# A four-batch attention and mixture-of-experts layer: its front written out batch by batch, SiLU as one operation, the next batch's scans inside the present one

## The chip, the cores and the metric

The kernel runs on one core of one Trainium2 chip. The metric is the device time of one launch in microseconds, and lower is better. Engines are named as in the profile: PE is the matrix engine (PEld its weight loads), DVE the vector engine, ACT the scalar engine, POOL GpSimd, SP the engine that only issues DMAs.

## The reference, cut to what matters

The input is 4 sequences ("batches" below) of 256 tokens with 256 channels. Two layers follow each other; both add to the residual.

```python
# attention-like half
z = bi_wkv(x, f, f, w, u, cond)             # two-way decay scans over the tokens, then sigmoid(x) * num / den
alpha = exp(-8 * softplus(lam) * sigmoid(z @ Wg.T + bg))
xbeta = sqrt(1 - alpha**2 + 1e-6) * sigmoid(z @ Wi.T + bi) * z
x = x + linear_scan(alpha, xbeta)           # h[t] = alpha[t] * h[t-1] + xbeta[t]
# feed-forward half
y = bi_wkv(x, f, f, w2, u2, cond)           # same keys f, other decays and bonus
s = sigmoid(y @ Wr.T)                       # router: best 2 of 8 experts, weights normalized
out = sum of 2 chosen experts: (silu(y @ wg.T) * (y @ wu.T)) @ wd.T
    + sum of 2 shared experts: (silu(y @ sg.T) * (y @ su.T)) @ sd.T
x = x + out
```

`bi_wkv` needs, per batch, four scans of 512 values per partition: forward and reverse, for `exp(k) * v` and for `exp(k)`. Its denominator is inverted, and the quotient is gated with a sigmoid.

## The kernel before, in words

Everything is held transposed: channels on partitions (two chunks of 128), tokens along the free axis. There are two stages.

The **front** (0 to about 155 us) treats the four batches one after another. For batch n, DVE computes the first `bi_wkv` (layer L = 0), whose result is `Z1` (L734). PE multiplies `Z1` with the two gate matrices (`project`, L980). ACT turns these into the decay `AL` and the factor `BT` (`gates`, `beta`, L499 to L520). DVE scans the recurrence (L747), which gives `X1T` (L750), and finishes the second `bi_wkv` (L = 1), whose result is `X2T` (L734 again). PE then transposes `X2T` to rows (L990), computes the router logits (L997) and starts the output rows with `X1T` (`x1_rows`, L1007).

The shared experts lag one batch: while batch n is computed, PE, ACT and DVE do the ten chunks (c = 0 to 9, two experts of five) of batch m = n - 1. For each chunk PE computes gate and up (`shared_gate_up`, L1018, four matmuls that run as eight), ACT takes the tanh of half the gate (`tanh_gate`, L543), DVE does two operations, (tanh + 1) times gate (`shared_mul`, L761) and that times up (`shared_out`, L767), and PE accumulates the down product (`shared_down`, L1029). The accumulators have four PSUM banks, so PE may compute chunk c only when the product of chunk c - 4 is done (semaphore `act_done`). The halves of SiLU leave a factor 2, which the matrix `IDENT2` and the scale of the output copy take out.

Each engine has its own instruction stream, ordered by the text; semaphores join them. On DVE, `front` lists the steps of one batch with the shared products between them. On PE, `batch` does gate/up 0 to 5, `project`, gate/up 6 to 9, and then come `shared_down`, `to_rows`, `x1_rows`. Batches 1 and 2 run in a loop (registers hold the addresses), batches 0 and 3 are written out. The function tables of ACT are chosen by the compiler: a table load stands ahead of each function that the present set lacks. `Z1` is also the buffer of the inverted denominators (`invert`, L491 to L493: exp of minus log); for L = 1 it may be overwritten only when `XB` has been made from it (L739), hence the wait in `invert`.

The **tail** starts with the routing: DVE turns the logits of all tokens into experts, weights and slots (L844 to L918), with one pair of counting matmuls on PE in between (L1065, L1066). POOL then scatters the 1024 rows twice to their slots by 16 indirect DMAs (L423), which SP's loads bring back as tiles of 128 rows, and 23 tiles go through gate/up, SiLU, down and an accumulating scatter to the output. PE does the shared experts of batch 3 while POOL scatters. The tail is not changed.

## Time and profile before

| | us |
|---|---|
| median of 3 timed runs | 366.72 |
| lowest and highest of them | 363.20 and 367.35 |
| profiled execution: its span, from the first to the last instruction | 361.4 |
| profiled execution: a time of its own beside the span | not given apart; the lowest run is 1.8 above this span |
| busy in the span: PE, DVE, ACT, POOL | 306.6, 187.6, 127.3, 69.7 |

The profile comes from one execution. Its times are from the first instruction on; `idle before` is the time for which an engine stood still, with the instruction that ended this. A clock of 1.00 is the full TensorE clock of 2.4 GHz, 0.50 is 1.2 GHz, and a value between them means that the stretch holds some of both. `x2` behind a row is a group of two equal instructions whose time is given as one.

### The profile page before, as it was taken

How to read it: one execution, taken by the hardware profiler on the slowest of the kernel's cores; microseconds unless marked ns; L12 is line 12 of the kernel's file. 1: busy time of each engine (PE TensorE's matmuls, PEld its weight loads, DVE VectorE, ACT ScalarE, POOL GpSimd, SP SyncE). 2: the span in 40 equal slices, each digit the busy share in tenths (PEclk: the TensorE clock that was granted, in tenths of full speed). 3: DMA queues.
4: the chain of work that ended last, by engine and by line, in shares of the span. 5: the costliest groups of instructions: out<-in, count | busy, mean ns of one | idle time of the engine just before them, and what ended most of it. 6: DMA issues, size and time to landing. Idle time of an engine off the chain costs nothing.

```text
span 361.4 us, 4627 instructions
## 1 busy us (share of the span) xinstructions
PE 306.6 (85%) x1297; PEld 230.8 (64%) x1298; DVE 187.6 (52%) x428; ACT 127.3 (35%) x234; POOL 69.7 (19%) x82
## 2 busy tenths in 40 slices
PE   0060899898989998999789999999999999999980
PEld 0040778786877887788546677667766776677660
DVE  5989889988999899674011122212222222122220
ACT  6025656664665576121032121212121212121210
POOL 5814000000000000057301211221122112211221
PEclk9997599999998999999989999999999999999996
DMA  8999930000000003995310221122113211321121
GB/s 256 443 336 369 426 152 2 0 29 0 0 0 31 0 1 112 378 381 196 103 44 20 49 37 29 29 49 39 29 30 49 38 29 29 50 38 29 29 22 21
DMA packets 15355, 35.28 MB, mean 98 GB/s; under 512 B 1648, under 2 KB 13040, under 8 KB 14064
## 3 DMA queue, kind: packets, MB, share of 16 engines
q1 hardware_dynamic: 11120, 29.86, 23.1%
q0 software_dynamic: 4080, 5.15, 9.0%
q10 hardware_dynamic: 144, 0.14, 0.3%
q8 instruction: 5, 0.08, 0.1%
q14 instruction: 6, 0.05, 0.0%
HBM read 25.62 MB, written 9.52 MB: 97 GB/s over the span
## 4 chain that ended last, share of the span: by engine, by line
PE 49%; DVE 24%; issue 9%; POOL 8%; ACT 5%; DMA 3%; DVEq 0%; ACTq 0%; POOLq 0%
PE ps L1103 28%; PE ps L1119 13%; POOL slots L423 4%; DVE sb_weights L685 4%; DVE sb_weights L688 4%; PE ps L1112 3%; DVE sb_gate_times_tanh L761 2%; DVE sb_weights L697 2%; PE ps L1029 1%; ACT L491 1%; PE ps L1092 1%; DVE sb_weights L718 1%; DVE sb_weights L702 1%; ACT sb_z_first L493 1%; ACT sb_z_first L491 1%
## 5 line engine op out<-in xcount | busy, mean ns | idle before, releaser
L1103 PE MATMUL ps<-sb_weights,sb_slot_x_t 128*128 x276 | 104.5, 529 | 0.8 <-ACT sb_slot_x_t L621 0.8
L1103 PEld LDWEIGHTS ps<-sb_weights,sb_slot_x_t 128*128 128x128 f32 x276 | 51.3, 192 | 47.6 <-issue 46.4
L1018 PE MATMUL ps<-sb_x_t,sb_weights 128*128 128x256 f32 x320 | 72.9, 386 | 2.5 <-DVE sb_shared_act L767 2.4
L1018 PEld LDWEIGHTS ps<-sb_x_t,sb_weights 128*128 128x128 f32 x320 | 61.6, 194 | 12.1 <-DVE sb_shared_act L767 3.7
L940 DVE TENSOR_TENSOR sb_weights<-sb_weights,ps 128x640 f32<-128x640 f32 x23 | 18.9, 821 | 93.6 <-PE ps L1103 93.6
L432 POOL DMA_INDIRECT out<-sb_weights,sb_slot_token_idx x23 | 35.8, 1555 | 143.7 <-DVE sb_slot_token_idx L948 140.7
L1119 PE MATMUL ps<-sb_weights 128*128 x230 | 53.5, 380 | 0.9 <-ACT sb_weights L617 0.9
L1119 PEld LDWEIGHTS ps<-sb_weights 128*128 128x128 f32 x230 | 43.7, 190 | 7.0 <-issue 1.1
L1029 PE MATMUL ps<-sb_weights,sb_shared_act 128*128 128x256 f32 x160 | 38.7, 396 | 5.4 <-DVE sb_shared_act L767 5.4
L423 POOL DMA_INDIRECT slots<-sb_x_rows,sb_slot_idx x16 | 15.6, 977 | 128.4 <-DVE sb_slot_idx L909 123.8
L617 ACT COPY sb_weights<-ps 128x640 f32<-128x640 f32 x23 | 15.9, 692 | 69.5 <-PE ps L1112 69.5
L1029 PEld LDWEIGHTS ps<-sb_weights,sb_shared_act 128*128 128x128 f32 x160 | 31.0, 197 | 12.1 <-DVE sb_shared_act L767 7.8
L613 ACT ACTIVATE sb_weights<-ps 128x640 f32<-128x640 f32 x23 | 16.2, 703 | 58.6 <-PE ps L1103 58.6
L980 PE MATMUL ps<-sb_z_first,sb_w_in 128*128 128x256 f32 x64 | 16.4, 415 | 21.1 <-DVE sb_z_first L787 21.1
L947 DVE TENSOR_SCALAR sb_weights<-ps,sb_slot_weight 128x256 f32<-128x256 f32 x23 | 11.1, 484 | 34.5 <-PE ps L1119 34.5
L980 PEld LDWEIGHTS ps<-sb_z_first,sb_w_in 128*128 128x128 f32 x64 | 13.4, 212 | 22.9 <-issue 20.8
L543 ACT ACTIVATE sb_tanh_gate<-ps 128x256 f32<-128x256 f32 x40 | 14.4, 378 | 36.2 <-DVE sb_shared_act L767 19.8
L761 DVE SCALAR_TENSOR_TENSOR sb_gate_times_tanh<-sb_tanh_gate,ps 128x256 f32<-128x256 f32 x40 | 16.5, 412 | 4.9 <-ACT sb_tanh_gate L543 4.9
L688 DVE TENSOR_TENSOR_SCAN sb_weights<-sb_weights 128x515 f32<-128x515 f32 x16 | 18.8, 1215 | 0.4
L685 DVE TENSOR_TENSOR_SCAN sb_weights<-sb_weights 128x515 f32<-128x515 f32 x16 | 18.7, 1207 | 0.0
L767 DVE TENSOR_TENSOR sb_shared_act<-sb_gate_times_tanh,ps 128x256 f32<-128x256 f32 x40 | 16.7, 419 | 1.1
L1112 PE MATMUL ps<-sb_ident,sb_weights 128*128 128x128 f32 x115 | 16.4, 273 | 0.8 <-DVE sb_weights L940 0.8
(145 smaller groups left out, 264.9 us busy)
## 6 DMA issues: line engine op xcount, KB each, us to landing
sb_weights<-wall SPq DMA_DIRECT2D x10, 1920.0 KB, 15.6
slots<-sb_zero_row SPq DMA_DIRECT2D x1, 3120.0 KB, 25.9
sb_slot_rows<-slots SPq DMA_DIRECT2D x24, 130.0 KB, 2.1
out<-sb_base_rows SPq DMA_DIRECT2D x4, 256.0 KB, 2.1
sb_weights<-fT SPq DMA_DIRECT2D x1, 768.0 KB, 5.7
sb_weights<-xT SPq DMA_DIRECT2D x1, 768.0 KB, 7.2
out<-sb_weights,sb_slot_token_idx POOLq DMA_INDIRECT x23, 3.8
sb_weights<-fT SPq DMA_DIRECT2D x1, 256.0 KB, 3.6
```

Of the source, the lines that this page charges most:

```text
L423: g.indirect_dma_start(slots, bass.IndirectOffsetOnAxis(SLI[:, j:j + 1], axis=0), XR[:, tt, :], None).then_inc(s_rows_done, 16)
L432: g.indirect_dma_start(out, bass.IndirectOffsetOnAxis(TI[:, p:p + 1], axis=0), YB[:, p, :], None, compute_op=ALU.add).then_inc(s_acc, 16)
L685: last = v.tensor_tensor_scan(SBK[:, k, ::-1], D[L][:, ::-1], EK[:, k, ::-1], 0.0, ALU.mult, ALU.add)
L688: last = v.tensor_tensor_scan(SF[:, k, :], D[L], EK[:, k, :], 0.0, ALU.mult, ALU.add)
L761: v.scalar_tensor_tensor(TGG[:, c % 2, :], TG[:, c % 2, :], 1.0, PS[:, c % 4, 0:T], ALU.add, ALU.mult).then_inc(s_tgg_done, 1)
L940: v.tensor_tensor(GA, SG, psGU[p][:, I:2 * I], ALU.mult).then_inc(s_ga_done, 1)
L980: last = mm(ps[:, ec * T:(ec + 1) * T], WIN[:, g, dc, ec * P:(ec + 1) * P], Z1[:, dc, :], start=(dc == 0), stop=(dc == CC - 1))
L1018: last = mm(PS[:, c % 4, g * T:(g + 1) * T], WE[:, E + j, a0:a0 + P], X2T[:, hc, :], start=(hc == 0), stop=(hc == CC - 1))
L1029: last = mm(psB[:, tt * C:(tt + 1) * C], ACTS[:, j, ic, tt * P:(tt + 1) * P], WE[:, E + j, a0:a0 + C], start=False, stop=(j + tt + ic == N ...
L1103: last = mm(psGU[p][:, b0:b0 + n], XST[:, p, hc, :], wflat[:, bass.ds(e * WCOLS + (hc * GU + b0), n)], start=(hc == 0), stop=(hc == CC - 1))
L1112: last = nc.tensor.transpose(psA[:, ic * P:(ic + 1) * P], GA[:, ic * P:(ic + 1) * P], IDENT[:, :])
L1119: last = mm(psGU[p][:, GU:GU + C], GAT[:, ic * P:(ic + 1) * P], wflat[:, bass.ds(e * WCOLS + (DOWN + ic * C), C)], start=(ic == 0), stop=( ...
```

## The change

It touches the front alone. What it does:

- **SiLU in one operation.** ACT computes SiLU itself (`shared_silu`, L518) in place of tanh, DVE multiplies once per chunk (`shared_out`, L742); the product L761 and its buffer, the matrix `IDENT2` and the scale of the output copy go. 30 products go in batches 1 to 3, 10 more in the tail.
- **Table sets by hand.** Four small functions on ACT load a named set: exp with tanh, exp with log, SiLU with tanh, and sqrt. One batch has five loads: exp/log, SiLU/tanh, exp/log, sqrt, SiLU/tanh. Before, a batch had five as well: log, exp, sqrt, log, exp.
- **Buffers of their own.** The inverted denominators get `RC`, the sigmoids of the two layers get a `TH` each, and `X2T` gets two halves, used in turn.
- **The front written out.** No loop and no address registers in the front; `first`, `snap` and the `n1` arguments go.
- **Another order.** DVE does the keys and forward scans of batch n + 1, L = 0, ahead of the quotient of batch n, L = 1, and the reverse scans behind its recurrence. The forward scans of L = 1 stand ahead of the quotient of L = 0. Shared products come in groups: 0 to 3 behind the reverse scans of L = 1, 4 and 5 behind the recurrence, 6 to 9 at the end. PE does gate/up 0 to 3, `project`, gate/up 4 to 7, down 0 to 3, gate/up 8 and 9, the rest of down, `to_rows`, `x1_rows`.

The core of the diff:

```diff
-BEFORE_PROJECT = 6
-BEFORE_BETA = 8
+EARLY = 4
...
-    X2T = sb("x2_t", [P, CC, T])
+    X2T = sb("x2_t", [P, 2, CC, T])
+    RC = sb("one_over", [P, CC, T])
...
-    TG = sb("tanh_gate", [P, 2, T])
-    TGG = sb("gate_times_tanh", [P, 2, T])
+    TG = sb("silu_gate", [P, 2, T])
...
-    TH = carve(late, used, CC * T)
+    TH = [carve(late, used, CC * T) for _ in range(2)]
...
-        def invert(n, n1, L):
-
-            act.wait_ge((s_den0, s_den1)[L], n1)
-            if L == 1:
-                act.wait_ge(s_xb0, n1)
-            a.activation(Z1[:, :, :], two(EU[L][:, 0, :]), ACT.Ln).then_inc((s_ln0, s_ln1)[L], 1)
...
+        def invert(n, L):
+            act.wait_ge((s_den0, s_den1)[L], n + 1)
+            a.activation(RC[:, :, :], two(EU[L][:, 0, :]), ACT.Ln).then_inc((s_ln0, s_ln1)[L], 1)
...
-            a.activation(TG[:, c % 2, :], PS[:, c % 4, 0:T], ACT.Tanh, scale=0.5).then_inc(s_tg_done, 1)
-
+            a.activation(TG[:, c % 2, :], PS[:, c % 4, 0:T], ACT.Silu).then_inc(s_tg_done, 1)
...
+        for n in range(1, B):
+            m = n - 1
+            exp_ln_set()
+            act.wait_ge(s_z1, n)
+            exp_uk(n, 1)
+            invert(n, 0)
+            silu_tanh_set()
+            for c in range(EARLY):
+                shared_silu(m, c)
+            if n + 1 < B:
+                decays(n + 1, 0)
+            gate_tanhs(n)
+            exp_ln_set()
+            alphas(n)
+            if n + 1 < B:
+                keys(n + 1)
+                exp_uk(n + 1, 0)
+            invert(n, 1)
+            sqrt_set()
+            beta(n)
+            silu_tanh_set()
+            for c in range(EARLY, EARLY + 2):
+                shared_silu(m, c)
+            tanh_x1(n)
+            if n + 1 < B:
+                tanh_x(n + 1)
+                decays(n + 1, 1)
+            for c in range(EARLY + 2, NSH * IC):
+                shared_silu(m, c)
+            if n + 1 == B:
...
+                base_rows(m)
             else:
-                next_keys(n, n1)
-            base_rows(m, n)
-
-        with act.Fori(1, B - 1) as n:
-            n1 = act.snap(n + 1)
-            batch(n, n1, act.snap(n - 1), False)
-        batch(B - 1, B, B - 2, True)
-        rows(B - 1, B)
+                base_rows(m)
+                rows(n)
...
-        def shared_mul(m, c):
-
-            dve.wait_ge(s_tg_done, m * (NSH * IC) + (c + 1))
-            v.scalar_tensor_tensor(TGG[:, c % 2, :], TG[:, c % 2, :], 1.0, PS[:, c % 4, 0:T], ALU.add,
-                                   ALU.mult).then_inc(s_tgg_done, 1)
...
         def shared_out(m, c):
             j, ic = divmod(c, IC)
-            dve.wait_ge(s_tgg_done, m * (NSH * IC) + (c + 1))
-            v.tensor_tensor(ACTS[:, j, ic, :], TGG[:, c % 2, :], PS[:, c % 4, T:2 * T],
+            dve.wait_ge(s_tg_done, m * (NSH * IC) + (c + 1))
+            v.tensor_tensor(ACTS[:, j, ic, :], TG[:, c % 2, :], PS[:, c % 4, T:2 * T],
                             ALU.mult).then_inc(s_act_done, 1)
...
-        def front(n, n1, m):
-            keys(n, n1)
-            scans(n, n1, 0, False)
-            scans(n, n1, 0, True)
-            neg_logits(m, n)
-            euk_v(n, n1, 0)
-            sums(n, n1, 0)
-            shared_act(m, 0)
-            euk_v(n, n1, 1)
-            gated(n, n1, 0, Z1, (lambda: shared_mul(m, 1), lambda: shared_out(m, 1)))
-            scans(n, n1, 1, False)
-            shared_act(m, 2)
-            shared_act(m, 3)
-            scans(n, n1, 1, True)
-            shared_act(m, 4)
-            shared_act(m, 5)
-            sums(n, n1, 1)
-            shared_act(m, 6)
-            attention(n, n1)
-            shared_act(m, 7)
-            gated(n, n1, 1, X2T, (lambda: shared_mul(m, 8), lambda: shared_out(m, 8),
-                                  lambda: shared_mul(m, 9)))
-            shared_out(m, 9)
...
+        for n in range(1, B):
+            m = n - 1
+            euk_v(n, 0)
+            sums(n, 0)
+            neg_logits(m)
+            euk_v(n, 1)
+            dve.wait_ge(s_ns0, n + 1)
+            scans_forward(n, 1)
+            quotient(n, 0)
+            gated(n, 0, Z1[:, :, :])
+            scans_back(n, 1)
+            for c in range(EARLY):
+                shared_out(m, c)
+            sums(n, 1)
+            if n + 1 < B:
+                key_min(n + 1)
+            gate_input(n)
+            if n + 1 < B:
+                keys(n + 1)
+                dve.wait_ge(s_ns1, n + 1)
+                scans_forward(n + 1, 0)
+            quotient(n, 1)
+            recurrence(n)
+            for c in range(EARLY, EARLY + 2):
+                shared_out(m, c)
+            if n + 1 < B:
+                scans_back(n + 1, 0)
+            gated(n, 1, X2T[:, n % 2, :, :])
+            for c in range(EARLY + 2, NSH * IC):
+                shared_out(m, c)
+        neg_logits(B - 1)
...
-        def batch(n, n1, m):
-            shared_gate_up(m, range(BEFORE_PROJECT))
-            project(n, n1)
-            shared_gate_up(m, range(BEFORE_PROJECT, NSH * IC))
...
+        for n in range(1, B):
+            m = n - 1
+            shared_gate_up(m, range(0, 4))
+            project(n)
+            shared_gate_up(m, range(4, 8))
+            shared_down(m, 0, range(0, 4))
+            shared_gate_up(m, range(8, 10))
+            shared_down(m, 0, range(4, 5))
+            if n + 1 < B:
+                shared_down(m, 1, range(IC))
```

On DVE, in the second half of a batch, these rows stood one after another (`sb_x_t` is `X1T` at L750 and `X2T` at L734, `sb_gate_times_tanh` is the product L761, `sb_shared_act` the product that PE waits for):

```order
L739 SCALAR_TENSOR_TENSOR sb_weights<-sb_weights,sb_z_first 128x2x256
L745 SCALAR_TENSOR_TENSOR sb_weights<-sb_weights 128x2x256
L747 SCALAR_TENSOR_TENSOR sb_weights<-sb_weights 128x515
L750 ISA
L750 TENSOR_TENSOR sb_x_t<-sb_weights 128x512
L760 REGISTER_ALU
L761 SCALAR_TENSOR_TENSOR sb_gate_times_tanh<-sb_tanh_gate,ps 128x256
L767 TENSOR_TENSOR sb_shared_act<-sb_gate_times_tanh,ps 128x256
L715 TENSOR_TENSOR sb_weights<-sb_weights,sb_z_first 128x512
```

In the same place of the change (L722 is the old L739, L665 the keys of the next batch, L676 its forward scans, L704 to L711 the quotient of L = 1, L727 to L732 the recurrence):

```order
L722 SCALAR_TENSOR_TENSOR sb_weights<-sb_weights,sb_z_first 128x2x256
L665 TENSOR_TENSOR sb_weights<-sb_weights 128x2x256
L676 SCALAR_TENSOR_TENSOR sb_weights<-sb_weights 128x515 x2
L704 TENSOR_TENSOR sb_weights<-sb_weights,sb_one_over 128x512
L707 SCALAR_TENSOR_TENSOR sb_weights<-sb_weights,sb_params,sb_one_over 128x512
L711 SCALAR_TENSOR_TENSOR sb_weights<-sb_weights 128x512
L727 SCALAR_TENSOR_TENSOR sb_weights<-sb_weights 128x2x256
L729 SCALAR_TENSOR_TENSOR sb_weights<-sb_weights 128x515
L732 TENSOR_TENSOR sb_x_t<-sb_weights 128x512
L742 TENSOR_TENSOR sb_shared_act<-sb_silu_gate,ps 128x256 x2
L680 SCALAR_TENSOR_TENSOR sb_weights<-sb_weights 128x515 x2
L717 SCALAR_TENSOR_TENSOR sb_x_t<-sb_weights 128x512
```

Keys, two scans and the whole quotient now stand between the gate input and the recurrence, and the fifth shared product (c = 4) stands behind all of these; before, a shared product followed the recurrence with nothing new ahead of it.

On PE, this was the last written-out batch before the change (L1018 gate/up of a chunk in four calls, L980 the gates, L1029 down, L990 the transposes, L997 the router):

```order
L1018 MATMUL ps<-sb_x_t,sb_weights 128x256 x24
L980 MATMUL ps<-sb_z_first,sb_w_in 128x256 x8
L1018 MATMUL ps<-sb_x_t,sb_weights 128x256 x16
L1029 MATMUL ps<-sb_weights,sb_shared_act 128x256 x15
L990 MATMUL ps<-sb_ident,sb_x_t 128x128 x4
```

And this is batch 1 or 2 in the change (L988 gate/up, L952 the gates, L997 down, L961 the transposes, L968 the router, L977 the output rows):

```order
L988 MATMUL ps<-sb_x_t,sb_weights 128x256 x16
L952 MATMUL ps<-sb_z_first,sb_w_in 128x256 x8
L988 MATMUL ps<-sb_x_t,sb_weights 128x256 x16
L997 MATMUL ps<-sb_weights,sb_shared_act 128x256 x8
L988 MATMUL ps<-sb_x_t,sb_weights 128x256 x8
L997 MATMUL ps<-sb_weights,sb_shared_act 128x256 x12
L961 MATMUL ps<-sb_ident,sb_x_t 128x128 x4
```

The gates now stand behind four chunks in place of six, and chunks 8 and 9 stand behind eight of the down matmuls; the first of these two chunks waits for product 4.

On ACT, from the gate tanhs to the next shared chunk, the change has (L481 and L486 the gate tanhs, L493 `AL`, L497 and L499 the start of `BT`, L450 the exponentials of the next keys, L460 those of the bonus, L474 and L476 the inversion, L503 the square root, L518 SiLU):

```order
L486 ACTIVATE sb_weights<-ps,sb_params 128x256 x2
L440 ACT_TABLE_LOAD
L493 ACTIVATE sb_weights<-sb_weights,sb_params 128x256 x2
L497 ACTIVATE sb_weights<-sb_weights 128x512
L499 ACTIVATE sb_weights<-sb_weights,sb_params 128x512
L450 ACTIVATE sb_weights<-sb_weights 128x2x256
L460 ACTIVATE sb_weights<-sb_weights,sb_params_in 128x256 x2
L474 ACTIVATE sb_one_over<-sb_weights 128x512
L476 ACTIVATE sb_one_over<-sb_one_over 128x512
L446 ACT_TABLE_LOAD
L503 ACTIVATE sb_weights<-sb_weights,sb_params 128x512
L443 ACT_TABLE_LOAD
```

A table load now stands ahead of `AL`, and the keys of the next batch, its bonus and the inversion come ahead of the square root; before, two shared chunks stood there and the next keys were computed at the end of the batch.

## Rows read from the trace of the kernel before

**Rows 1.** Busy time by batch: window, length, PE, PEld, DVE, ACT, POOL, PEclk, DMA.

```profile
73.20:109.10 35.90, 32.38 (x156) 27.79 (x156) 32.84 (x56) 22.66 (x41) 0.00 (x0) 1.00 0.02 7
...
109.10:145.10 36.00, 34.07 (x156) 28.97 (x156) 32.90 (x57) 22.63 (x41) 0.00 (x0) 0.95 0.13 43
```

**Rows 2.** DVE in time: `X2T` of batches 2 and 3.

```profile
108.46 0.68 DVE L734 SCALAR_TENSOR_TENSOR sb_x_t<-sb_weights 128x512 f32<-128x512 f32 x1
...
144.44 0.68 DVE L734 SCALAR_TENSOR_TENSOR sb_x_t<-sb_weights 128x512 f32<-128x512 f32 x1
```

**Rows 3.** DVE in time: first batch of the loop, where it waits or does a product.

```profile
38.75 0.69 DVE L672 TENSOR_TENSOR sb_weights<-sb_weights 128x512 f32<-128x512 f32 x1 [0.83 <-ACT sb_weights L458]
...
50.43 0.69 DVE L715 TENSOR_TENSOR sb_weights<-sb_weights,sb_z_first 128x512 f32<-128x512 f32 x1 [1.26 <-ACT sb_z_first L493]
51.04 0.75 DVE L718 SCALAR_TENSOR_TENSOR sb_weights<-sb_weights,sb_params,sb_z_first 128x512 f32<-128x512 f32 x1
...
52.97 0.69 DVE L734 SCALAR_TENSOR_TENSOR sb_z_first<-sb_weights 128x512 f32<-128x512 f32 x1
53.57 2.35 DVE L688 TENSOR_TENSOR_SCAN sb_weights<-sb_weights 128x515 f32<-128x515 f32 x2
55.83 0.40 DVE L761 SCALAR_TENSOR_TENSOR sb_gate_times_tanh<-sb_tanh_gate,ps 128x256 f32<-128x256 f32 x1
56.26 0.42 DVE L767 TENSOR_TENSOR sb_shared_act<-sb_gate_times_tanh,ps 128x256 f32<-128x256 f32 x1
```

**Rows 4.** ACT in time: a load and exp, then gates and a tanh pair.

```profile
48.48 1.28 ACT L493 ACT_TABLE_LOAD   x1
49.77 0.63 ACT L493 ACTIVATE sb_z_first<-sb_z_first 128x512 f32<-128x512 f32 x1
...
129.77 0.83 ACT L499 ACTIVATE sb_weights<-ps,sb_params 128x256 f32<-128x256 f32 x2
130.64 1.09 ACT L504 ACTIVATE sb_weights<-sb_weights,sb_params 128x256 f32<-128x256 f32 x2
...
133.00 0.72 ACT L516 ACTIVATE sb_weights<-sb_weights,sb_params 128x512 f32<-128x512 f32 x1
```

**Rows 5.** DVE in time: the recurrence of batch 3.

```profile
138.36 1.23 DVE L747 TENSOR_TENSOR_SCAN sb_weights<-sb_weights 128x515 f32<-128x515 f32 x1
139.63 0.69 DVE L750 TENSOR_TENSOR sb_x_t<-sb_weights 128x512 f32<-128x512 f32 x1
```

**Rows 6.** PE in time: after batch 0, then batches 2 and 3.

```profile
37.63 1.12 PE L990 MATMUL ps<-sb_ident,sb_x_t 128*128 128x128 f32 x4 [10.96 <-DVE sb_x_t L787]
...
109.53 4.54 PE L1029 MATMUL ps<-sb_weights,sb_shared_act 128*128 128x256 f32 x12 [0.57 <-DVE sb_shared_act L767]
113.91 0.60 PE L990 MATMUL ps<-sb_ident,sb_x_t 128*128 128x128 f32 x4
...
116.13 10.90 PE L1018 MATMUL ps<-sb_x_t,sb_weights 128*128 128x256 f32 x48
126.86 3.62 PE L980 MATMUL ps<-sb_z_first,sb_w_in 128*128 128x256 f32 x16
130.32 7.07 PE L1018 MATMUL ps<-sb_x_t,sb_weights 128*128 128x256 f32 x32
137.22 5.78 PE L1029 MATMUL ps<-sb_weights,sb_shared_act 128*128 128x256 f32 x26
```

**Rows 7.** PE's granted clock: window, length, PE, PEclk, DMA share, GB/s.

```profile
44.00:46.00 2.00, 2.00 (x7) 0.67 1.05 445
...
110.00:112.00 2.00, 2.00 (x7) 0.55 0.00 0
112.00:114.00 2.00, 2.00 (x7) 0.60 0.00 0
```

**Rows 8.** The end of the front in time: counting matmuls and slot numbers.

```profile
151.57 0.48 PE L1065 MATMUL ps<-sb_chosen,sb_tri 128*128 128x64 f32 x2
...
155.50 0.17 DVE L909 CAST sb_slot_idx<-sb_slot_f 128x16 uint32<-128x16 f32 x1
```

373 lines of the change are left out of this document (166 added, 207 removed).

## The prediction

> **What bounds the kernel now.** I read three views: the busy time by batch, then DVE, ACT and PE in order of time, then the granted clock in slices of 2 us. The first puts the front at one rate: 35.9 and 36.0 us for a batch [rows 1], and `X2T` of batch 3 comes 35.98 us after that of batch 2 [rows 2]. In such a batch DVE is busy for 32.9, ACT for 22.7, PE for 32.4 at full clock. DVE stands still for little more than 2 us, in the waits for the inverted denominator (1.26) and for the next keys' exp (0.83) [rows 3], so DVE sets the pace, with PE's 32 us close behind. The reader is to see this closeness: whatever is taken off DVE can give no more than 4 us a batch before PE stops it, and less if a chain through all three engines is longer than PE's own work.
>
> The front ends on the path: the slot numbers are ready at 155.67 (155.50 and 0.17), some 4.1 us after the counting matmuls start on PE [rows 8]. POOL's 16 scatters and the tail follow and are not changed, so a shift of the slot numbers is a shift of the end. That is the time that I sum.
>
> **The pieces, with their prices.** On DVE an operation on 512 values takes 0.69 (0.75 with a column as scalar), and the next one starts 0.60 later if it doesn't wait for it (50.43 to 51.04), 0.72 if it does (its 0.69 and a hand-over). A pair of scans takes 2.26 to the next start (53.57 to 55.83), one product 0.42 [rows 3]; the recurrence's scan 1.27 to the next start [rows 5]. On ACT a table load takes 1.28, and what needs it starts 1.29 after the load began (48.48 to 49.77) [rows 4]. On PE 32 matmuls of a front chunk take 6.90 (130.32 to 137.22), so 0.2156 each; `project` takes 3.46; transposes, router and output rows 2.22 (113.91 to 116.13) [rows 6].
>
> **Part by part.**
>
> *SiLU in one operation.* Ten products L761 go from each batch. A product holds DVE for 0.33 to 0.43, from start to start [rows 3], so some 3.8 us a batch. SiLU from PSUM on 256 values is not in the trace. Its bounds are 0.28 (what tanh holds ACT today) and twice that; I take tanh's price, since both are one table function of one size. ACT has 13 us free in a batch, so even the upper bound, 2.8 us a batch, costs the path only the pair in the chain below, 0.6.
>
> *Table sets by hand.* Five loads a batch before and after: nothing saved in number. Two of them now lie in the chain (below), at 1.29 each. [...] The trace has the activation 1.29 us after the load begins. [...]
>
> *Buffers of their own.* The wait of the inversion for `XB` goes. In its place DVE's order decides when the denominator is asked for.
>
> *Written out, no registers.* Nothing but the loop's branches and address steps, at 0.1 to 0.2 each and some five a batch: at most 1 us, already inside the batch's 35.95.
>
> *`IDENT2` gone.* POOL makes one matrix less in the first 3 us, ahead of work that waits for DVE: nothing. From below and above: 0 to 0.3.
>
> *The order.* This decides. The first `Z1` in question, of batch 1, is written at 53.66 today (52.97 and 0.69). From it go the wait for the keys (0.83), key minimum and products ahead of it (0.33, 0.78, 0.66) and the wait of 1.26; the forward scans of L = 1 come in ahead (2.26): 52.06.
>
> Then I follow one batch from `Z1` written (time 0). On DVE, reverse scans 2.17 and product 0 0.42, so 2.59. ACT's third SiLU has waited for this product (PSUM banks and the two halves of `TG`): two SiLUs 0.70, then decays and four gate tanhs, three pairs like L499's 0.83, 2.37: 5.66. The load 1.29, `AL`, square and identity 2.20 (L504, L514, L516 [rows 4]), exp of the next keys 0.65: 9.80. Behind that DVE waits: keys 0.72, forward scans 2.26, quotient 1.98, product with `BT` 0.72, scan 1.27, `X1T` 0.60, and only then product 4, 0.42, with 0.05 to PE: 17.82.
>
> PE meanwhile does `project` 3.46, chunks 4 to 7 6.90, and 16 down matmuls 3.45: with 0.05 it is done at 13.86 and stands until 17.82, **3.96 us**, since chunk 8 needs the bank of product 4. After that: chunks 8 and 9 3.45, 24 down matmuls 5.17, rows and router 1.25, output rows 0.97, chunks 0 to 3 6.90: 17.74 to the next `project`. The other arm, transposes (0.6 behind the down matmuls), copy of the rows, load, bonus exp, product, scans, quotient, `Z1`, comes to 9.22 + 0.65 + 1.31 + 0.89 + 0.64 + 2.26 + 2.10 + 0.69 = 17.76. Both meet: the batch takes 17.82 + 17.76 = **35.6**, for 35.95 today. The DVE time saved ends as a wait of DVE for ACT's exp and of PE for product 4.
>
> Batch 3 has no next keys and scans. Its chain is 0.80 + 0.65 + 2.98 shorter, but must wait for the inversion instead (exp of minus log, 1.28): 14.7, so PE stands 0.9. `Z1` is written at 52.06, 87.64, 123.22. PE then needs 14.7 + 3.45 + 5.17 + 1.25 + 1.72 (chunk 0 of batch 3) = 26.3, and starts the counting matmuls at 149.5. The 4.1 us to the slot numbers give 153.6, that is 2.0 earlier than 155.67.
>
> **The clock.** Before its 12 down matmuls at 109.53 PE had stood 1.24 and 0.57 us, and its clock fell to 0.50 at 110.2 and came back at 113.6: slices at 0.55 and 0.60 hold 1.8 and 1.6 us at 1.2 GHz [rows 7], and 12 matmuls took 4.54 [rows 6] instead of 2.6. At half speed these 3.4 us lose 1.7 of work. Today that falls where DVE sets the pace, and costs nothing. In the change PE stands 3.96 us in batches 1 and 2, twice what made it fall there, and what follows (chunks 8, 9, down, rows) is on the chain. I count one fall for each: 2 x 1.7 = 3.4.
>
> Sum: -2.0 + 3.4 = **+1.4**. The slot numbers come at 157.0, the span is 361.4 + 1.4 = 362.8. What lies around the span isn't changed. The median of the runs is 5.3 above the profiled span and the lowest run 1.8 above; the profile is from a quick execution, and I carry the difference over to the median: 366.72 + 1.4 = 368.1, stated as **368.0**.
>
> **The rivals.**
>
> *No fall of the clock.* The same chain, without the loss: -2.0, 364.7; with one fall 366.4. For it: a wait of 1.76 us in batch 2 cost no clock. Against: 3.96 is more than double. Chance 0.17.
>
> *PE-bound after all.* If product 4 reached PE within 13.9 us of `Z1`, both waits and both falls would go: -2.0 - 2 x 3.96 = -9.9, so 356.8. Half-way (waits of 2 us, no fall) it is 361. For it: the front's busy sums, 29 on DVE after the products go, 32 on PE. Against: it takes 4 us off a chain of which every piece has a row. Chance 0.14.
>
> *The clock comes back late.* After batch 0 PE resumed at 37.63 [rows 6] and had full clock only at 45.3 [rows 7]: 7.7 us at half, 3.85 lost. If each of the two waits costs that, the falls are 7.7 in place of 3.4: +5.7, 372.4, slower. It decides from a loss of 2.85 a wait on (5.7 - 2.0 is 1%). For it: the wait is long. Against: at 37.63 PE had stood 10.96 us and then ran small matmuls, here full ones. Chance 0.21.
>
> [...] In the trace exp follows its load at once in all six cases of L493, so 0.04. [...]
>
> **How the numbers follow.** Forecast 0.44, no or one fall 0.17, PE-bound 0.14, late clock 0.21, loads 0.04. A measurement of this kernel can tell about 1% (3.7 us) from no change. Forecast and no fall lie within it: 0.61. Faster by over 1% 0.14, slower 0.25. For 8 in 10 the range goes from 363.0 (between no fall and half-way) to 372.5 (the late clock). The forecast's own range is 365.5 to 370.
>
> **What would show each step.** In the profile after: about 35.6 us between two `X2T` without the clock, some 37 with it; PE idle near 4 us ahead of L988 in batches 1 and 2, released by DVE L742, under 1 in batch 3; DVE idle about 2 us at L665, ahead of the keys, released by ACT L450; slices at 0.50 behind PE's waits; DVE busy about 29 a batch; the first activation 1.29 after its load. I am wrong if PE's waits are under 2 us (then the chain is shorter than its rows), or if they are there and the clock stays at 1.00.

## The result and the profile after

| | before | after |
|---|---|---|
| median of 4 runs each, same chip | 364.98 | 368.82 |
| lowest and highest | 363.20, 367.35 | 367.00, 369.55 |
| span of the profiled execution | 361.4 | 367.4 |
| mean granted clock in it | 0.964 | 0.950 |

The change makes the kernel slower: ratio 1.0147, 95% interval 1.0114 to 1.0179. The ratio is formed from fast runs alone, and two of the four runs of before took 3.5 to 4.2 us longer than the other two, so it is not the quotient of the two medians, which is 1.0105. The profiled execution of after took 369.16 in all, 1.8 more than its span.

DVE did get its work off: it is busy for 29.4 us a batch in place of 32.8 [rows 1]. But a batch has become longer, not shorter. Busy time of after from one `project` to the next, columns as in [rows 1]:

```profile
53.03:92.97 39.94, 36.77 (x157) 31.15 (x157) 29.40 (x46) 22.82 (x41) 0.00 (x0) 0.87 0.02 8
92.97:130.94 37.97, 33.80 (x157) 29.07 (x157) 29.41 (x46) 22.71 (x41) 0.00 (x0) 0.96 0.02 8
```

One batch takes 39.94 us and the next 37.97, for 35.9 before. The forecast's chain has two arms: from `project` to chunk 8, and from chunk 8 to the next `project`. PE in order of time, its waits of 0.9 us and more behind batch 0, and what starts each arm (L952 is `project`, L988 gate/up, L1029 the counting):

```profile
53.03 5.41 PE L952 MATMUL ps<-sb_z_first,sb_w_in 128*128 128x256 f32 x16 [2.73 <-DVE sb_z_first L717]
...
71.89 6.69 PE L988 MATMUL ps<-sb_x_t,sb_weights 128*128 128x256 f32 x16 [3.09 <-DVE sb_shared_act L742]
...
92.97 3.72 PE L952 MATMUL ps<-sb_z_first,sb_w_in 128*128 128x256 f32 x16
...
111.12 5.41 PE L988 MATMUL ps<-sb_x_t,sb_weights 128*128 128x256 f32 x16 [4.07 <-DVE sb_shared_act L742]
...
130.94 3.72 PE L952 MATMUL ps<-sb_z_first,sb_w_in 128*128 128x256 f32 x16
...
145.93 3.72 PE L988 MATMUL ps<-sb_x_t,sb_weights 128*128 128x256 f32 x16 [0.92 <-DVE sb_shared_act L742]
...
157.73 0.40 PE L1029 MATMUL ps<-sb_chosen,sb_tri 128*128 128x64 f32 x2
```

The forecast's two waits are there, ahead of chunk 8 and released by product 4: 4.07 in batch 2 for 3.96 foreseen, 3.09 in batch 1; and 0.92 in batch 3 for 0.9. A third, of 2.73 ahead of the first `project`, was not foreseen. At or behind all three long ones the clock fell (columns as in [rows 7], with the busy times of PEld, DVE, ACT and POOL between):

```profile
54.00:56.00 2.00, 2.00 (x6) 1.62 (x5) 1.88 (x4) 0.36 (x2) 0.00 (x0) 0.51 0.00 0
56.00:58.00 2.00, 2.00 (x7) 1.58 (x6) 1.94 (x4) 1.88 (x6) 0.00 (x0) 0.64 0.05 12
70.00:72.00 2.00, 0.11 (x1) 0.11 (x1) 1.97 (x4) 0.46 (x1) 0.00 (x0) 0.77 0.00 0
72.00:74.00 2.00, 2.00 (x5) 1.64 (x6) 2.00 (x3) 2.00 (x6) 0.00 (x0) 0.50 0.00 0
74.00:76.00 2.00, 2.00 (x6) 1.55 (x6) 1.67 (x4) 0.32 (x2) 0.00 (x0) 0.50 0.00 0
76.00:78.00 2.00, 2.00 (x7) 1.59 (x6) 0.42 (x1) 0.09 (x1) 0.00 (x0) 0.52 0.00 0
112.00:114.00 2.00, 2.00 (x7) 1.60 (x6) 2.00 (x3) 1.25 (x4) 0.00 (x0) 0.51 0.00 0
114.00:116.00 2.00, 2.00 (x8) 1.61 (x7) 1.32 (x4) 0.38 (x1) 0.00 (x0) 0.63 0.00 0
```

The first and third fall lie in two slices each (0.51 and 0.64 mean 1.96 and 1.44 us at half clock), so 3.4 us, and lose 1.7 us of work, as the one of before did [rows 7]: the 16 matmuls of `project` took 5.41 at the first fall and 3.72 a batch later. The second lasts from 71.1 to 77.9, and loses 3.0 us behind 71.89, where PE resumes. The chain through DVE in batch 2, one wait and then no gap that is not a hand-over:

```profile
92.22 0.69 DVE L717 SCALAR_TENSOR_TENSOR sb_z_first<-sb_weights 128x512 f32<-128x512 f32 x1
...
95.09 0.73 DVE L742 TENSOR_TENSOR sb_shared_act<-sb_silu_gate,ps 128x256 f32<-128x256 f32 x2
...
102.92 0.69 DVE L665 TENSOR_TENSOR sb_weights<-sb_weights 128x512 f32<-128x512 f32 x1 [2.24 <-ACT sb_weights L450]
103.75 2.35 DVE L676 TENSOR_TENSOR_SCAN sb_weights<-sb_weights 128x515 f32<-128x515 f32 x2
106.01 0.67 DVE L704 TENSOR_TENSOR sb_weights<-sb_weights,sb_one_over 128x512 f32<-128x512 f32 x1
...
108.78 1.23 DVE L729 TENSOR_TENSOR_SCAN sb_weights<-sb_weights 128x515 f32<-128x515 f32 x1
...
110.65 0.74 DVE L742 TENSOR_TENSOR sb_shared_act<-sb_silu_gate,ps 128x256 f32<-128x256 f32 x2
```

It is the forecast's chain in its order: `Z1` written at 92.91, product 0 at 95.09, keys at 102.92 behind a wait for ACT's exp (2.24, "about 2" foreseen), scans, quotient, recurrence, product 4 at 110.65, PE at 111.12. On ACT the load and what follows it:

```profile
98.56 1.28 ACT L440 ACT_TABLE_LOAD   x1
99.86 1.09 ACT L493 ACTIVATE sb_weights<-sb_weights,sb_params 128x256 f32<-128x256 f32 x2
...
108.22 0.66 ACT L518 ACTIVATE sb_silu_gate<-ps 128x256 f32<-128x256 f32 x2
```

L493 starts 1.30 behind its load; before, the exp started 1.29 behind its own [rows 4]. The two SiLUs of L518 are 0.66 together, and two tanhs of before 0.64 (L543 at 86.25), so SiLU costs what tanh did, as it was priced.

### The profile page after: what moved, and what is told of

Same layout as the page of the kernel before. It is cut to its first block, busy times and chain, and to the rows that moved or that the text cites. A ratio compares the mean times of both kernels' runs of the same rounds, so it can differ in the third digit from the quotient of the medians.

```text
span 367.4 us, 4450 instructions
## 1 busy us (share of the span) xinstructions
PE 309.6 (84%) x1297; PEld 234.5 (64%) x1298; DVE 173.5 (47%) x388; ACT 129.4 (35%) x235; POOL 69.3 (19%) x80
## 4 chain that ended last, share of the span: by engine, by line
PE 56%; DVE 18%; ACT 7%; POOL 7%; issue 6%; DMA 3%; DVEq 0%; POOLq 0%; ACTq 0%
PE ps L1068 27%; PE ps L1084 13%; PE ps L988 5%; PE ps L997 4%; POOL slots L405 4%; DVE sb_weights L676 4%; PE ps L1077 3%; DVE sb_weights L680 2%; ACT L440 2%; PE ps L952 1%; DVE sb_weights L729 1%; PE ps L1057 1%; DVE sb_weights L707 1%; DMA out<-sb_weights,sb_slot_token_idx 1%; DMA sb_weights<-fT 1%
## 5 line engine op out<-in xcount | busy, mean ns | idle before, releaser
L988 PE MATMUL ps<-sb_x_t,sb_weights 128*128 128x256 f32 x320 | 76.4, 400 | 8.1 <-DVE sb_shared_act L742 8.1
L988 PEld LDWEIGHTS ps<-sb_x_t,sb_weights 128*128 128x128 f32 x320 | 64.2, 203 | 18.6 <-DVE sb_shared_act L742 9.3
L952 PE MATMUL ps<-sb_z_first,sb_w_in 128*128 128x256 f32 x64 | 19.2, 468 | 24.1 <-DVE sb_z_first L756 21.2
L997 PE MATMUL ps<-sb_weights,sb_shared_act 128*128 128x256 f32 x160 | 35.9, 380 | 0.0
L997 PEld LDWEIGHTS ps<-sb_weights,sb_shared_act 128*128 128x128 f32 x160 | 30.4, 190 | 4.0
L952 PEld LDWEIGHTS ps<-sb_z_first,sb_w_in 128*128 128x128 f32 x64 | 14.9, 239 | 27.7 <-issue 20.9
L518 ACT ACTIVATE sb_silu_gate<-ps 128x256 f32<-128x256 f32 x40 | 14.1, 380 | 40.2 <-PE ps L988 21.0
L742 DVE TENSOR_TENSOR sb_shared_act<-sb_silu_gate,ps 128x256 f32<-128x256 f32 x40 | 15.6, 417 | 16.0 <-ACT sb_silu_gate L518 16.0
L676 DVE TENSOR_TENSOR_SCAN sb_weights<-sb_weights 128x515 f32<-128x515 f32 x16 | 18.8, 1216 | 0.5
L1077 PEld LDWEIGHTS ps<-sb_ident,sb_weights 128*128 128x128 f32 x115 | 13.3, 141 | 1.1 <-DVE sb_weights L912 1.0
```

The lines of the kernel that those rows point to most:

```text
L676: v.tensor_tensor_scan(SF[:, k, :], D[L], EK[:, k, :], 0.0, ALU.mult, ALU.add)
L952: last = mm(ps[:, ec * T:(ec + 1) * T], WIN[:, g, dc, ec * P:(ec + 1) * P], Z1[:, dc, :], start=(dc == 0), stop=(dc == CC - 1))
L988: last = mm(PS[:, c % 4, g * T:(g + 1) * T], WE[:, E + j, a0:a0 + P], X2T[:, m % 2, hc, :], start=(hc == 0), stop=(hc == CC - 1))
L997: last = mm(psB[:, tt * C:(tt + 1) * C], ACTS[:, j, ic, tt * P:(tt + 1) * P], WE[:, E + j, a0:a0 + C], start=False, stop=(j + tt + ic == N ...
L1077: last = nc.tensor.transpose(psA[:, ic * P:(ic + 1) * P], GA[:, ic * P:(ic + 1) * P], IDENT[:, :])
```

## The experiments

The theory after the result (**A**): the products taken off DVE are worth nothing, since the new order put a chain through ACT, DVE and PE in DVE's place, and PE's waits on it bring its clock down, which is paid again on the chain. Rivals are named with each run. Eleven kernels ran, in three groups; each ratio is to the kernel before on the same chip, whose medians were 363.62 (for e_fill, e_early01, e_scans_late, e_two_ops), 364.04 (e_again, e_silu_alone, e_buffer_alone, e_order) and 363.98 (the other three). The ratios are formed as above and differ from the quotients of the medians by up to 0.6%. `PE's waits` are those ahead of `project` of batch 1 and of chunk 8 in batches 1 and 2 (with the order of before, in e_order and in e_order_front, the longest in the same stretches), `falls` those of the clock in the front of the profiled execution, behind batch 0.

| run | median us | ratio, 95% interval | span | PE's waits | falls |
|---|---|---|---|---|---|
| e_again (the change) | 369.00 | 1.0107, 1.0029 to 1.0185 | 367.1 | 2.13, 4.08, 4.08 | 2 |
| e_fill | 364.44 | 0.9991, 0.9951 to 1.0032 | 362.2 | under 0.4, 0.44, 0.62 | 0 |
| e_early01 | 366.08 | 1.0054, 1.0012 to 1.0095 | 364.6 | 1.76, 3.10, 3.10 | 2 |
| e_scans_late | 365.67 | 1.0026, 0.9986 to 1.0066 | 364.0 | 2.26, 3.03, 3.02 | 1 |
| e_two_ops | 372.65 | 1.0229, 1.0152 to 1.0306 | 370.1 | 2.80, 3.43, 5.07 | 3 |
| e_silu_alone | 364.59 | 0.9953, 0.9901 to 1.0005 | 366.4 | 1.30, 1.71, 1.71 | 2 |
| e_buffer_alone | 362.18 | 0.9952, 0.9919 to 0.9986 | 360.6 | 1.58, 0.80, 0.80 | 0 |
| e_products45 | 361.69 | 0.9934, 0.9906 to 0.9962 | 359.4 | 1.53, 2.06, 2.06 | 1 |
| e_order_pe | 368.80 | 1.0122, 1.0062 to 1.0181 | 367.7 | 1.59, 4.07, 4.08 | 2 |
| e_order_front | 356.36 | 0.9778, 0.9720 to 0.9837 | 355.0 | under 0.4, 1.44, 0.55 | 0 |
| e_order | 354.99 | 0.9710, 0.9652 to 0.9769 | 353.3 | 1.14, 0.57, 0.77 | 0 |

**The clock by itself.** `e_fill` gives PE something to do while it waits: matmuls on old data into a PSUM bank that is free then, whose results nobody reads. It changes no order.

```diff
+        def filler(m, calls, done):
+            if calls:
+                pe.wait_ge(s_thi, done)
+            for _ in range(calls):
+                mm(psI[:, 0:C], WE[:, E, 0:P], X2T[:, m % 2, 0, :], start=True, stop=True)
...
             shared_gate_up(m, range(0, 4))
+            filler(m, 5 if n == 1 else 0, n)
             project(n)
             shared_gate_up(m, range(4, 8))
             shared_down(m, 0, range(0, 4))
+            filler(m, 8 if n + 1 < B else 0, n + 1)
             shared_gate_up(m, range(8, 10))
```

> The changed kernel with matmuls whose product nobody reads: 5 on PE ahead of the gates of batch 1 and 8 ahead of chunk 8 in batches 1 and 2, where PE stood for 2.7, 3.1 and 4.1 us. They take 2.2 and 3.5 us at full clock and keep PE busy. Theory A (the chain from the first result to product 4 is longer than PE's work, and the low clock behind the waits lies on it): the clock stays at 1.00 from 46 us to the end of the front, the 6.5 us lost at 1.2 GHz come back, the batches take 36 us and the time falls by 4 to 6.5, to about 363.5. Theory B (the low clock is hidden, as it was in batch 2 before; the chain of ACT and DVE alone sets the batch): no change, within 1 us of the changed kernel.

PE of `e_fill` in order of time, `project` and the groups behind the fillers:

```profile
53.39 3.62 PE L952 MATMUL ps<-sb_z_first,sb_w_in 128*128 128x256 f32 x16
...
71.25 3.72 PE L988 MATMUL ps<-sb_x_t,sb_weights 128*128 128x256 f32 x16 [0.44 <-DVE sb_shared_act L742]
...
89.36 3.72 PE L952 MATMUL ps<-sb_z_first,sb_w_in 128*128 128x256 f32 x16
...
107.52 3.72 PE L988 MATMUL ps<-sb_x_t,sb_weights 128*128 128x256 f32 x16 [0.62 <-DVE sb_shared_act L742]
...
125.64 3.72 PE L952 MATMUL ps<-sb_z_first,sb_w_in 128*128 128x256 f32 x16
```

The granted clock stays at 1.00 from 46 to 160. Batches are 35.97 and 36.28 from `project` to `project`, and counting starts 5.3 us earlier, at 152.44. So the falls cost the change 4 to 6 us (by the ratios, 1.0107 to 1.0147 against 0.9991, of 364), and without them it is where before is: the chain alone, at 36 us a batch, gains nothing over DVE's 35.9. Theory B, that the low clock is hidden, falls.

**Which part of the chain.** `e_scans_late` moves the next batch's keys and both its scans behind products 4 and 5; `e_early01` moves two products ahead of the reverse scans of L = 1.

```diff
-            if n + 1 < B:
-                keys(n + 1)
-                dve.wait_ge(s_ns1, n + 1)
-                scans_forward(n + 1, 0)
             quotient(n, 1)
             recurrence(n)
             for c in range(EARLY, EARLY + 2):
                 shared_out(m, c)
             if n + 1 < B:
+                keys(n + 1)
+                dve.wait_ge(s_ns1, n + 1)
+                scans_forward(n + 1, 0)
                 scans_back(n + 1, 0)
```

> The changed kernel with one part undone on DVE: keys and both pairs of scans of the next batch stand behind the recurrence and products 4 and 5. Theory A: product 4 no longer waits for keys and scans (3.0 us), but for the inverted denominator, so PE stands about 3 us in place of 4 there and another 1.3 at products 6 and 7, which the scans now hold up; in all 0 to 2 us less than the changed kernel, 367 to 369. Theory C (the scans put inside are what makes it slower): 4 us less or more, at or below the kernel before.

```diff
             gated(n, 0, Z1[:, :, :])
+            for c in range(2):
+                shared_out(m, c)
             scans_back(n, 1)
-            for c in range(EARLY):
+            for c in range(2, EARLY):
                 shared_out(m, c)
```

> The changed kernel with products 0 and 1 ahead of the reverse scans of L = 1, not behind. Theory A: the SiLUs of chunks 2 and 3, and behind them the gate tanhs, no longer wait for the reverse scans; the chain to product 4 gets 1.1 us shorter in each batch, PE stands 2.9 in place of 4, and the time falls by 2.5 to 4, to about 365.5. Theory D (the chain starts at the gates on PE, not at DVE's scans): no change.

Each takes 1.0 us off PE's waits (3.02 and 3.10 for 4.08). For `e_early01` that is about what was foreseen (1.1), and theory D, under which nothing changes, falls. For `e_scans_late` it is less than what was moved: the scans and keys alone are 3. There DVE waits at the quotient instead:

```profile
101.81 0.69 DVE L704 TENSOR_TENSOR sb_weights<-sb_weights,sb_one_over 128x512 f32<-128x512 f32 x1 [4.22 <-ACT sb_one_over L476]
```

The inverse (L476) stands behind the next keys and the bonus on ACT, so 4.22 us of wait take the place of the scans. Undoing the move on one engine alone leaves ACT's order in the chain. `e_scans_late` came 1.3 us below its expected range; only one of its three waits was followed by a fall in the profiled execution, which may be why, but no run shows it. By the time alone theory C is not excluded, as the interval holds 1; what speaks for A is the 4.22 us.

`e_two_ops` adds the second product of before to each chunk, as a dead operation (its result goes nowhere).

```diff
+    TGG = sb("second_product", [P, 2, T])
...
+            v.scalar_tensor_tensor(TGG[:, c % 2, :], TG[:, c % 2, :], 1.0, PS[:, c % 4, 0:T], ALU.add, ALU.mult)
```

> The changed kernel with SiLU's saving on DVE taken back: a second product of the same size as the old one (tile plus 1, times the gate) ahead of each shared product, its result unused. Theory A: only those that stand in the chain count, about 1 us a batch, 3 in all: 371.5 to 373. Theory E (DVE sets the pace, as before): 3.8 us a batch, 11 or more: 380.

DVE is busy for 32.5 us a batch in it, as before the change, and 6.3 idle:

```profile
93.79:132.57 38.78, 33.64 (x156) 28.91 (x157) 32.52 (x56) 22.77 (x41) 0.00 (x0) 0.96 0.02 7
```

Ten more operations of 0.33 put 3.3 us of work on DVE and lengthened the batch by 0.8 (38.78 for 37.97). So DVE's sum does not bound the change, and most of what it lost did not stand on the path. The share that does is what three batches add up to: counting starts at 160.36 here and at 157.73 in after, which had three falls as well.

**Parts of the change alone, in the kernel before.** `e_silu_alone` has SiLU in one operation, the ten products gone and `IDENT2` an identity, with order, loop and buffers of before and table loads where the compiler puts them.

```diff
-            a.activation(TG[:, c % 2, :], PS[:, c % 4, 0:T], ACT.Tanh, scale=0.5).then_inc(s_tg_done, 1)
+            a.activation(TG[:, c % 2, :], PS[:, c % 4, 0:T], ACT.Silu).then_inc(s_tg_done, 1)
...
-            v.scalar_tensor_tensor(TGG[:, c % 2, :], TG[:, c % 2, :], 1.0, PS[:, c % 4, 0:T], ALU.add,
-                                   ALU.mult).then_inc(s_tgg_done, 1)
...
-            dve.wait_ge(s_tgg_done, m * (NSH * IC) + (c + 1))
-            v.tensor_tensor(ACTS[:, j, ic, :], TGG[:, c % 2, :], PS[:, c % 4, T:2 * T],
+            dve.wait_ge(s_tg_done, m * (NSH * IC) + (c + 1))
+            v.tensor_tensor(ACTS[:, j, ic, :], TG[:, c % 2, :], PS[:, c % 4, T:2 * T],
```

> The kernel before, with one part of the change alone: SiLU in one ScalarE operation and the ten products L761 of a batch gone from VectorE; order, buffers and loop as before, table loads where the compiler sets them. DVE loses 3.8 us of work a batch (10 x 0.38), ACT gains loads at 1.28 us each, since SiLU's table is not the one of exp and log: about four more a batch, 5.1 us, on an engine that was busy for 22.7 of 35.9 us. Theory A (a saving on DVE ends as a wait for ACT in whatever order, the loads stand in the chain): a batch takes 35 to 38 us, and the time is 362 to 371. Theory G (before is bound by DVE's sum alone, so the products are worth their 3.8 us a batch): 31.5 to 32.5 us a batch, PE sets the pace, and the time is 352 to 357.

```profile
91.68:127.48 35.80, 32.38 (x157) 27.77 (x156) 29.30 (x46) 30.53 (x47) 0.00 (x0) 1.00 0.02 8
```

The batch takes 35.80, for 35.98 at the same place before: nearly nothing gained. DVE is busy for 29.30 us, 3.5 less than in [rows 1], for 3.8 expected. ACT is busy for 30.5 us, 7.9 more. I had expected four loads more; there are six (11 in this stretch, for five), which at 1.28 make 7.7, for 5.1 expected. That SiLU's table is neither that of exp nor that of log shows on ACT (L543 is SiLU here, L504 and L493 are exp, L491 is log):

```profile
94.53 1.28 ACT L504 ACT_TABLE_LOAD   x1
95.82 1.09 ACT L504 ACTIVATE sb_weights<-sb_weights,sb_params 128x256 f32<-128x256 f32 x2
...
117.93 0.38 ACT L543 ACTIVATE sb_tanh_gate<-ps 128x256 f32<-128x256 f32 x1
118.33 1.28 ACT L491 ACT_TABLE_LOAD   x1
...
122.46 0.63 ACT L493 ACTIVATE sb_z_first<-sb_z_first 128x512 f32<-128x512 f32 x1
123.10 1.28 ACT L543 ACT_TABLE_LOAD   x1
124.40 0.66 ACT L543 ACTIVATE sb_tanh_gate<-ps 128x256 f32<-128x256 f32 x2
```

A load of 1.28 us stands between SiLU and log, between exp and SiLU, and between SiLU's set, in which the gate tanhs ran at 93.68, and the exp of L504. Before, tanh followed the exp of 85.72 at 86.25, and the exp of L504 followed the gate tanhs of 93.79 at 94.66, both without a load. DVE's waits show what the loads do:

```profile
87.31 0.69 DVE L715 TENSOR_TENSOR sb_weights<-sb_weights,sb_z_first 128x512 f32<-128x512 f32 x1 [2.41 <-ACT sb_z_first L493]
...
100.64 0.42 DVE L765 TENSOR_TENSOR sb_shared_act<-sb_tanh_gate,ps 128x256 f32<-128x256 f32 x1 [1.44 <-ACT sb_tanh_gate L543]
...
103.02 0.69 DVE L745 SCALAR_TENSOR_TENSOR sb_weights<-sb_weights 128x512 f32<-128x512 f32 x1 [1.35 <-ACT sb_weights L520]
```

Its 10 runs spread from 361.25 to 368.80, and the interval of its ratio holds 1. The span of 366.4 has a fall of 6.8 us at 146 and one of 3.4 at 75; the stretch shown has none. Since the six loads come with the edit, this run doesn't say what the ten products are worth by themselves in the order of before; that stays open.

`e_buffer_alone` has only the buffer `RC` for the inverse and no wait for `XB`.

```diff
+    RC = sb("one_over", [P, CC, T])
...
-            if L == 1:
-                act.wait_ge(s_xb0, n1)
-            a.activation(Z1[:, :, :], two(EU[L][:, 0, :]), ACT.Ln).then_inc((s_ln0, s_ln1)[L], 1)
+            a.activation(RC[:, :, :], two(EU[L][:, 0, :]), ACT.Ln).then_inc((s_ln0, s_ln1)[L], 1)
```

> The kernel before, with one part of the change alone: the inverse of the denominator gets a buffer of its own, so that the log of L = 1 no longer waits for POOL's product XB. Before, DVE waited 1.26 us for the inverse at 50.43. Theory A (the buffer alone lets the inversion start earlier by what it waited for XB, and DVE then goes on sooner): 0 to 1.26 us a batch less, 361 to 366, DVE's wait ahead of the quotient under 0.6. Theory H (the wait for XB was no wait: log follows the denominator at once in either): same time within 0.3%, DVE's wait stays at 1.26.

The batch takes 35.38 for 35.98 (`project` at 91.05 and 126.43, before at 90.88 and 126.86), and the median is 1.9 us lower, by the interval 0.5 to 2.9. The trace accounts for 1.0 of it: counting starts at 150.59 for 151.57. So the time went as theory A has it, and not the same as rival H has it, though the interval's end is close to that. Of the wait H was right and A wrong; DVE's 1.25 is still there:

```profile
86.55 0.69 DVE L714 TENSOR_TENSOR sb_weights<-sb_weights,sb_one_over 128x512 f32<-128x512 f32 x1 [1.25 <-ACT sb_one_over L492]
```

That is the quotient of L = 0, which never waited for `XB`. The quotient of L = 1 is the one that gained. Before, DVE waited 0.35 there; here it doesn't (L714 at 105.32):

```profile
105.59 0.69 DVE L715 TENSOR_TENSOR sb_weights<-sb_weights,sb_z_first 128x512 f32<-128x512 f32 x1 [0.35 <-ACT sb_z_first L493]
```

So of the change's parts this one is good by itself. Writing out the loop was not run alone.

**The order.** `e_again` is the changed kernel once more, as the measure of its group.

> The changed kernel itself once more, on the chip of these runs, as the measure for them. Both theories: ratio 1.010 to 1.020, batches of 38 to 40 us in the stretch with a fall of the clock, PE waits of about 2.7, 3.1 and 4.1 us, and the granted clock at 0.50 behind each of them. If the number of falls differs from the three of the first profile, the times differ by 1.7 to 3.4 us for each, and the falls are then what varies between executions.

```profile
53.11 3.72 PE L952 MATMUL ps<-sb_z_first,sb_w_in 128*128 128x256 f32 x16 [2.13 <-DVE sb_z_first L717]
...
71.27 5.41 PE L988 MATMUL ps<-sb_x_t,sb_weights 128*128 128x256 f32 x16 [4.08 <-DVE sb_shared_act L742]
...
91.07 3.72 PE L952 MATMUL ps<-sb_z_first,sb_w_in 128*128 128x256 f32 x16
...
109.23 5.41 PE L988 MATMUL ps<-sb_x_t,sb_weights 128*128 128x256 f32 x16 [4.08 <-DVE sb_shared_act L742]
...
129.04 3.72 PE L952 MATMUL ps<-sb_z_first,sb_w_in 128*128 128x256 f32 x16
...
155.84 0.40 PE L1029 MATMUL ps<-sb_chosen,sb_tri 128*128 128x64 f32 x2
```

Here the wait of 2.13 is followed by no fall, both waits ahead of chunk 8 are 4.08, and the batches take 37.96 and 37.97. This is the forecast's case. Counting starts 1.9 earlier than in the first profile, and yet the span is only 0.3 shorter, since the tail, which the change leaves alone, took 1.6 more. There, too, the clock falls, where PE waits 2.5 to 2.7 us for the first slot rows: for 3.4 us in after, from 187.2, and for 6.8 us in `e_again`, from 185.0, which is 1.7 us of work more. The slices in which they begin (first fence after, second `e_again`):

```profile
184.00:186.00 2.00, 0.00 (x0) 0.00 (x0) 0.00 (x0) 0.00 (x0) 0.00 (x0) 1.00 0.49 130
186.00:188.00 2.00, 1.12 (x5) 0.74 (x6) 0.47 (x3) 1.21 (x3) 0.00 (x0) 0.79 0.01 3
```

```profile
184.00:186.00 2.00, 1.14 (x5) 0.67 (x6) 0.47 (x3) 1.23 (x3) 0.00 (x0) 0.76 0.02 7
186.00:188.00 2.00, 2.00 (x3) 0.91 (x4) 0.00 (x0) 0.00 (x0) 0.00 (x0) 0.50 0.47 144
```

`e_products45` is the smallest edit that theory A suggests.

```diff
             quotient(n, 1)
-            recurrence(n)
             for c in range(EARLY, EARLY + 2):
                 shared_out(m, c)
+            recurrence(n)
```

> The changed kernel with products 4 and 5 ahead of the recurrence on VectorE, and nothing else moved. Theory A (PE's waits of 3 to 4 us ahead of chunk 8 are the chain keys exp, keys, forward scans, quotient, recurrence, product 4): product 4 no longer stands behind the recurrence's 2.6 us (0.72, 1.27 and 0.60), but it now needs ACT's SiLU 4, which comes some 5.6 us behind keys exp (exp, log and exp of the inverse, a load, the square root, a load, the SiLU). So the waits shrink by 1 to 2 us, to 2 to 3 us, the granted clock still falls behind them or just does not, and the time is 361 to 367, ratio 0.992 to 1.007. Theory I (PE's waits come from its own order, chunks 8 and 9 in one piece behind four gate and up chunks and four down chunks): product 4 in another place changes nothing, 368 to 370.

```profile
69.08 5.41 PE L988 MATMUL ps<-sb_x_t,sb_weights 128*128 128x256 f32 x16 [2.06 <-DVE sb_shared_act L742]
...
88.88 3.72 PE L952 MATMUL ps<-sb_z_first,sb_w_in 128*128 128x256 f32 x16
...
105.02 3.72 PE L988 MATMUL ps<-sb_x_t,sb_weights 128*128 128x256 f32 x16 [2.06 <-DVE sb_shared_act L742]
...
124.07 3.72 PE L952 MATMUL ps<-sb_z_first,sb_w_in 128*128 128x256 f32 x16
```

The waits are halved, to 2.06, one fall is left, the second batch takes 35.19, and the kernel is 0.7% faster than before, and some 2% faster than the change. Swapping two steps makes the change a small gain.

`e_order` writes the whole order anew with that aim. On ACT the inversion of L = 1 comes before the next keys; on DVE products 4 and 5 come before the recurrence, and the next scans behind it; on PE down chunks stand one by one between gate and up chunks.

```diff
+            shared_out(m,0)
+            shared_out(m,1)
+            dve.wait_ge(s_ns0, n + 1)
+            scans_forward(n, 1)
             scans_back(n, 1)
-            for c in range(EARLY):
-                shared_out(m, c)
             sums(n, 1)
+            shared_out(m,2)
+            shared_out(m,3)
...
             if n + 1 < B:
                 keys(n + 1)
-                dve.wait_ge(s_ns1, n + 1)
-                scans_forward(n + 1, 0)
             quotient(n, 1)
+            shared_out(m,4)
+            shared_out(m,5)
             recurrence(n)
...
+            if n + 1 < B:
+                scans_forward(n + 1, 0)
+            shared_out(m,7)
             gated(n, 1, X2T[:, n % 2, :, :])
...
+            if n + 1 < B:
+                scans_back(n + 1, 0)
```

> The changed kernel's buffers, SiLU and table sets, with the order inside a batch written anew. The inversion of L = 1 comes ahead of the next batch's keys exp, products 4 and 5 on VectorE come ahead of the recurrence, the next batch's forward scans behind the recurrence and its reverse scans behind product 9, and PE takes its down-projections one chunk at a time between the gate and up chunks, so that no matmul of PE waits for keys exp or scans. Theory A (the change loses because one chain runs ACT's keys exp, DVE's scans and recurrence, product 4, PE's chunk 8, and because PE's waits on it bring its clock down): without that chain PE's waits are under 1.5 us each, a batch takes 32.5 to 34.5 us in place of 38 to 40, the granted clock stays at 1.00 from 50 us on, and the time is 353 to 359 beside 363 to 367 of before (ratio 0.970 to 0.985). Theory F (the front is bound by the sum of table loads and hand-overs, wherever they stand): batches stay at 35 us or more and the time is 362 to 368.

```profile
84.55:117.49 32.94, 32.12 (x158) 27.85 (x157) 29.13 (x46) 22.37 (x40) 0.00 (x0) 1.00 0.03 9
```

A batch takes 32.94 us, of which PE is busy for 32.12, at full clock throughout: the front is now all but bound by PE, as the rival "PE-bound after all" had it for the change. 355.0 is 2.9% less than before by the ratio (2.5% by the medians) and about 4% less than the change. Theory F, under which batches stay at 35 us or more, falls. Two kernels divide that order.

> The changed kernel with the PE order of e_order alone: down-projections one chunk at a time between gate and up chunks. ACT and DVE as in the changed kernel. Theory A (the bank of chunk 8 comes free with product 4, whose place on DVE is not moved): PE has the same work ahead of chunk 8 and waits for the same product, 3 to 4 us in batches 1 and 2, perhaps split over chunks 6 and 8, falls of the clock as before, 367 to 371. Theory I (the order of PE was what e_order gained by): waits under 1.5 us, 355 to 361.

> The orders of ACT and DVE of e_order, with the PE order of the changed kernel (chunks 4 to 7, four down chunks, chunks 8 and 9). Theory A (what counts is that products 4 and 5 do not stand behind scans and recurrence): PE's waits ahead of chunk 8 are under 1.5 us, but chunks 6 and 7 can now be late, since products 2 and 3 come behind the reverse scans and no down chunk stands between to fill: 0.5 to 2 us a batch; the time is 354 to 361. Theory I: the waits stay at 3 us or more and the time at 366 to 370.

PE's new order alone does nothing (368.80, waits of 4.07 and 4.08 as in the change, batches of 39.03 and 37.97). ACT's and DVE's alone give nearly all (356.36; batches of 33.39 and 32.93). Theory I falls on both. PE's longest wait in batch 2, first in `e_order_pe`, then in `e_order_front`:

```profile
110.06 5.41 PE L988 MATMUL ps<-sb_x_t,sb_weights 128*128 128x256 f32 x16 [4.08 <-DVE sb_shared_act L742]
```

```profile
92.49 3.72 PE L1000 MATMUL ps<-sb_x_t,sb_weights 128*128 128x256 f32 x16 [0.55 <-DVE sb_shared_act L748]
```

## Why the prediction was right in direction and low in size

It gave 368.0 with a range of 363.0 to 372.5, and the median is 368.82. But it called a result within 1% the likeliest, and gave "slower by over 1%" a quarter; the measured +1.5% lies there. Against 364.98, the median of before beside it, the change costs 3.8 us, and between the two profiled spans 6.0, for 1.4 forecast. That 368.0 and 368.82 lie so close is in part luck: the forecast stands on 366.72, a median of three runs of before, and from 364.98 the same 1.4 would give 366.4. The slot numbers came at 161.75 (161.58 and 0.17) for 157.0 foreseen. Step by step, on the profile after:

- **The bound.** Right for the change. DVE busy 29.4 us a batch ("about 29"), no engine busy for the whole of it (PE 33.8 of 37.97), and the place of each wait in the chain as named: L988 behind L742, L665 behind L450. `e_two_ops` shows that DVE's sum doesn't set its pace, `e_products45` and `e_order_front` show which chain does. That DVE set the pace before the change rests on the busy times and waits of its trace; no run tests it alone.
- **SiLU's price, the table loads.** Right: 0.66 for two, 1.28 a load, what needs it 1.29 or 1.30 later. `e_silu_alone` has six more loads and 7.9 us more of ACT's busy time, 1.31 each. The forecast's 0.04 for loads that cost more than their row was the author's estimate; no run shows such a load: in the chain it takes its 1.28 and the next operation starts 1.30 behind its start (98.56 to 99.86).
- **`IDENT2`, and the start.** Missed by 0.9. `Z1` of batch 1 was written at 53.0 (PE took it at 53.03) for 52.06 foreseen. 0.7 of it stands in batch 0: `key_min(1)` (L638) now precedes the reciprocal there, and takes 0.83. The forecast priced `key_min` only where it goes.

```profile
29.43 0.83 DVE L638 TENSOR_SCALAR sb_weights<-sb_weights 128x512 f32<-128x512 f32 x1
30.18 3.34 DVE L747 RECIPROCAL sb_one_over<-sb_weights 128x512 f32<-128x512 f32 x1
```

- **First arm, 17.82.** 18.15 in batch 2 (92.97 to 111.12), 18.16 twice in `e_again`. `AL`, square and identity took 2.41 (99.86 to 102.27) for 2.20, and keys held DVE for 0.83 in place of 0.72.
- **Second arm, 17.76.** 18.12 in batch 2 (19.82 less the 1.7 of the clock); from chunk 8 to ACT's load it took 10.0 without the clock for 9.87 foreseen, and the quotient to `Z1` 2.25 for 2.10. Both arms together make 36.3 for 35.6 without the clock: `e_fill` shows 35.97 and 36.28.
- **Batch 3.** 26.8 from `project` to counting (130.94 to 157.73) for 26.3; the wait 0.92 for 0.9.
- **The clock.** Right in kind and low in size: three falls for two, and one of twice the length. Batch 1 took 1.97 longer than batch 2 with that: 0.71 in its first arm (18.86 for 18.15) and 1.26 in its second (21.08 for 19.82). The step that failed is "I count one fall for each": it looked for waits from batch 1's `project` on, and not at the 2.73 us ahead of it, which PE has with four chunks ahead of `project` in place of six. PE had done the four at 50.3 (42.66 and 7.63), so the forecast's own 52.06 for `Z1` held a wait of 1.8 there that it never named. The late return of the clock was a rival with 0.21; it came in one fall of three.

The sum: 0.97 at the start, 0.67 + 0.67 in two batches' chain, 0.49 in batch 3, 1.97 from the clock, and 0.08 back in the routing make the 4.7 us of the slot numbers. So the terms of the chain did more (2.8) than the falls (2.0). Of the 2.8, 0.7 is `key_min` in batch 0; the rest are pieces of 0.1 to 0.2 each. Some of them are hand-overs that the forecast left out: before, L509 followed L504 after 0.99 without a wait, and now L497 waits for L493 and starts 1.12 behind it. `e_again` shows the same without the third fall: with two falls of 3.4, as forecast, its slot numbers come at 159.86, still 2.8 late.

What the change lost by is shown by `e_fill` (4 to 6 us for the clock) and by `e_products45` (some 6 to 8 us for one place in the order, clock included); the two overlap, since the swap also takes falls away. That SiLU and the buffers do no harm is shown by `e_order`, which has them. What SiLU is worth in that order is not shown: no run has it with two products a chunk. DVE is busy for 29.1 of 32.94 us there, and ten products of 0.38 would, as an estimate, fill the batch.

## What to carry to other kernels

When work is taken off the busiest engine, add up the chain through all engines before counting the gain; a product that frees a PSUM bank belongs ahead of work that nobody waits for yet (`e_products45`: PE's waits 2.06 us for 4.08). Where PE waits on that chain as long as here (2.73 to 5.07 us, with a fall in 13 of 14 cases), price a fall of the clock behind the wait as well (3.4 or 6.8 us at half, so up to 1.7 or 3.4 us of work), and look at every wait, also at the one ahead of the first round. And a regression whose chain is known can be an order away from a gain: the same operations, sorted anew, went from a ratio of 1.0147 to one of 0.9710.

## What the runs showed of the hardware

- **Falls of the clock came in two lengths.** Behind a wait in the front, PE's clock stayed at half for 3.4 us (as the first and third in after, both in `e_again`, the one in `e_products45`) or for 6.8 (71.1 to 77.9 in after, the same place in `e_two_ops` and `e_order_pe`, batch 3 of `e_silu_alone`). The same kernel had either at the same place: ahead of chunk 8 of batch 1 it was 6.8 behind a wait of 3.09 in after and 3.4 behind one of 4.08 in `e_again`, and in the tail 3.4 behind 2.71 in after and 6.8 behind 2.47 in `e_again`.
- **Which waits a fall followed.** In the front, behind single waits of 1.91 (batch 3 of `e_two_ops`) and less there was none; where a short one followed close, there was in some (1.71 and 0.23 in `e_silu_alone`, in two batches of three). Behind 2.06 it fell in one case of two, behind 2.13 and 2.26 in none, behind 2.73 and 2.80 in both, behind 3.02 to 3.10 in four of five, behind 3.43 to 5.07 in all seven. A fall of 3.4 us cost 1.7 us of work: the 16 matmuls of `project` took 5.41 us in the first fall of after, and 3.72 a batch later.
- **Matmuls on old data kept the clock up** (`e_fill`): with 13 extra calls in batch 1 and 8 in batch 2 it stayed at 1.00, and PE still stood 0.44 and 0.62 us ahead of chunk 8, so they held nothing up there.
